# Expert weights in four column sections on one queue, and the mask moved back, in a two-layer attention and expert kernel

**Profile.** The page is one execution under the profiler, slowest core; times in us unless marked ns, Lnnn a source line. Parts: engine busy times, 40 slices in busy tenths (PEclk is TensorE's granted clock), DMA queues, the critical chain, the costliest instruction groups (busy, mean ns, idle before and its releaser), DMA issues. The chain is left out here.

```text
span 131.9 us, 2908 instructions; the slowest of 8 cores (128.7 to 131.9 us)
## 1 busy us (share of the span) xinstructions
PE 118.5 (90%) x1012; PEld 100.7 (76%) x1012; DVE 76.4 (58%) x314; ACT 67.6 (51%) x199; POOL 33.9 (26%) x57
## 2 busy tenths in 40 slices
PE   7889999999999823999999999999999988998851
PEld 7878777777889611979999998999898866776430
DVE  5856597999988422261014215722831676879973
ACT  4055177899989602302000440013198587999850
POOL 8789930002600343000041000270000023024320
PEclk9999999999999995559999999999999999999998
DMA  4894797706799869269894000000000000000002
GB/s 117 160 334 157 177 217 182 203 23 140 155 250 145 303 149 332 89 138 302 167 323 167 0 5 2 0 2 0 5 0 0 0 0 5 0 5 5 0 0 80
DMA packets 8954, 14.31 MB, mean 109 GB/s; under 512 B 1804, under 2 KB 5132, under 8 KB 8940
## 3 DMA queue, kind: packets, MB, share of 16 engines
q1 hardware_dynamic: 8188, 12.23, 34.2%
q0 software_dynamic: 416, 1.45, 4.8%
q10 hardware_dynamic: 336, 0.45, 1.1%
HBM read 11.24 MB, written 2.87 MB: 107 GB/s over the span
## 5 line engine op out<-in xcount | busy, mean ns | idle before, releaser
L643 ACT ACTIVATE rel<-sm,mx 128x256 f32<-128x256 f32 (+1 forms) x48 | 24.4, 553 | 5.2 <-DVE mx L793 5.1
L793 DVE CUSTOM_DVE_ANT_0 sm<-PS,rel 128x256 f32<-128x256 f32 x32 | 17.9, 617 | 0.7 <-issue 0.7
L945 PE MATMUL PS<-w,w_mem 128*128 128x128 f32 x128 | 16.1, 282 | 0.0
L945 PE MATMUL PS<-rel,w_mem 128*128 128x128 f32 x128 | 15.6, 278 | 0.0
L945 PEld LDWEIGHTS PS<-w,w_mem 128*128 128x128 f32 x128 | 15.3, 196 | 0.2
L1076 PE MATMUL PS<-const_mem,rel 128*128 128x128 f32 x80 | 13.3, 296 | 2.4 <-issue 1.3
L492 POOL TENSOR_TENSOR rs<-rs,minus_half 128x1 f32<-128x1 f32 x10 | 5.9, 586 | 36.7 <-DVE rs L718 36.5
L945 PEld LDWEIGHTS PS<-rel,w_mem 128*128 128x128 f32 x128 | 14.9, 192 | 0.1
L586 ACT ACTIVATE wt<-PS 128x512 f32<-128x512 f32 (+1 forms) x21 | 11.5, 564 | 6.1 <-PE PS L1076 5.9
L1076 PEld LDWEIGHTS PS<-const_mem,rel 128*128 128x128 f32 x80 | 10.1, 166 | 4.4 <-issue 2.7
L793 DVE CUSTOM_DVE_ANT_0 sm<-PS,mask_add 128x256 f32<-128x256 f32 (+1 forms) x32 | 9.6, 353 | 5.5 <-issue 5.5
(11 more groups left out here) (177 smaller groups left out, 222.5 us busy)
## 6 DMA issues: line engine op xcount, KB each, us to landing
w_mem<-in_w SPq DMA_DIRECT2D x6, 512.0 KB, 6.3
w_mem<-in_w POOLq DMA_DIRECT2D x2, 512.0 KB, 12.4
wf_mem<-in_wf SPq DMA_DIRECT2D x1, 1024.0 KB, 13.8
band<-w_scr SPq DMA_DIRECT2D x4, 192.0 KB, 3.6
late_mem<-in_late SPq DMA_DIRECT2D x1, 768.0 KB, 14.5
rel<-e_scr SPq DMA_DIRECT2D x4, 158.0 KB, 3.8
w_scr<-w SPq DMA_DIRECT2D x8, 79.0 KB, 2.0
w_scr<-rel SPq DMA_DIRECT2D x8, 79.0 KB, 3.7
```

Source lines behind the costliest of these rows:

```text
L643: ins = A.activation(dst, sm[:, n % S_RING, i, 0:nk], ACT.Exp, bias=mx[:, a, h:h + 1], scale=-1.0, accum_out=sums[:, a, h:h + 1])
L793: ins = V.tensor_tensor_reduce(out=sm[:, n % S_RING, i, 0:nk], in0=bank(n % S_RING)[:, i * S:i * S + nk], in1=added, scale=1.0, scalar=3.0 ...
L945: ins = TE.matmul(dst, lhsT, rhs, start=i == 0, stop=i == len(pairs) - 1, **kw)
```

**Starting point.**

| | us |
|---|---|
| median of 3 runs | 133.89 (132.79 to 146.86) |
| the profiled execution, its own time | 133.69 |
| its span, slowest core (core 5) | 131.9 |
| spans of the cores | 128.7 to 131.9 |
| TensorE matmul busy | 118.5 (90%) |
| VectorE, ScalarE, GpSimd busy | 76.4, 67.6, 33.9 |
| mean granted TensorE clock, cores | 0.957 to 0.970 |
| DMA | 8954 packets, 14.31 MB, mean 109 GB/s |

**Reference program.**

```python
x = x + L0_xattn(layernorm(x), ctx, ctx)      # 16 heads, logits += q . rel_k[clip(k - q, -16, 16)], out += w . rel_v
x = x + L0_ffn(layernorm(x))                  # 4 experts, below
x = x + L1_xattn(layernorm(x), ctx, ctx)      # 16 heads, causal, and attention_mask
x = x + L1_ffn(layernorm(x))                  # ternary weight, activations rounded to 8 bits

def L0_ffn(x):                                # x: 256 tokens x 256
    expert_idx = argmax(x @ W_router, axis=-1)
    h = gelu(einsum('th,ehi->tei', x, W1) + b1)          # W1: 4 x 256 x 1024
    y = einsum('te,tei->ti', one_hot(expert_idx, 4), h) @ Wo + bo + x
    return layer_norm(y, gamma, beta)
```

**Patch.** W1 comes from the host packed as four sections, each of 256 columns of all experts (1 MB), which `up` waits for one after another. Each section is loaded in two pieces of 512 KB, 4 KB to a packet, all by SyncE, with pieces standing between the hops of tile 1. The first late weights and `bo` move from GpSimd's queue to SyncE's, ahead of the pieces. `read_band(0)` comes ahead of `write_probs(1)`. The bias parts are copied before the loads of `rel1`; the mask is loaded last, and GpSimd handles it after the power of tile 1's norm.

```diff
--- before.py
+++ after.py
@@ -53,8 +53,8 @@
 CENTRED_AT = 26
 FREE_BANK = 2
 WIDE = (BIT_EPS / 127.0) ** 2
-PARTS_LOADED = (2, 4, 6, 8)
-EXPERTS_BY_POOL = PARTS_LOADED[0]
+SECTIONS, PIECES = 4, 2
+SECTION = E * C * I // SECTIONS
 WAIT_FOR_QUERIES = 1
 
 
@@ -144,7 +144,7 @@
     scores 24, scores 25, scores 26, scores 27, scores 28, probs_T 27, scores 29, scores 30, scores 31, probs_T 30, probs_T 31
 """)
 POOL_ORDER = steps("""
-    ffn_stats 0, gelu 0, ffn_stats 1, ffn_out 0, l1_stats 0, l1_in 0, gelu 2, ffn_out 1, l1_stats 1, l1_in 1, scores 26, x3_stats 0, x3_stats 1
+    ffn_stats 0, gelu 0, ffn_stats 1, mask 0, ffn_out 0, l1_stats 0, l1_in 0, gelu 2, ffn_out 1, l1_stats 1, l1_in 1, scores 26, x3_stats 0, x3_stats 1
 """)
 
 NORM_KIND = {"ffn_stats": 1, "ffn_out": 2, "l1_stats": 3, "x3_stats": 4}
@@ -185,7 +185,7 @@
 
 
         w1_mem, wf_mem = sb("w1_mem", [P, E * C * I]), sb("wf_mem", [P, IC * D])
-        w1, wf = w1_mem[:, :].rearrange("p (e c i) -> p e c i", e=E, c=C), wf_mem[:, :].rearrange("p (i d) -> p i d", i=IC)
+        w1, wf = w1_mem[:, :].rearrange("p (n e c i) -> p n e c i", n=SECTIONS, e=E, c=C), wf_mem[:, :].rearrange("p (i d) -> p i d", i=IC)
         setup_at, pack_at = {}, {}
         for mem, packs_there, at in ((w1_mem, SETUP_PACKS, (E - 1) * C * I), (wf_mem, CONTEXT_PACKS, 0)):
             for pack, cols in packs_there.items():
@@ -330,7 +330,7 @@
         pack_loaded = {n: sem(f"pack_{n}_loaded") for n in (*SETUP_PACKS, "k", *CONTEXT_PACKS)}
         b1_ready, b1_zeroed, b1_split, oh_zeroed = sem("b1_ready"), sem("b1_zeroed"), sem("b1_split"), sem("oh_zeroed")
         b1_loaded, mask_loaded, wf_loaded = sem("b1_loaded"), sem("mask_loaded"), sem("wf_loaded")
-        w1_started, w1_loaded = sem("w1_started"), [sem(f"w1_loaded{half}") for half in range(2)]
+        w1_loaded = [sem(f"w1_loaded{section}") for section in range(SECTIONS)]
         scr_zeroed, stored = [sem(f"scr_zeroed{t}") for t in range(T)], sem("stored")
         band_written = [sem("band_written0_low"), sem("band_written0_high"), sem("band_written1")]
         rel_loaded = [sem("rel_loaded0_low"), sem("rel_loaded0_high"), sem("rel_loaded1")]
@@ -386,12 +386,6 @@
                 yield g, slice(ROWS * g, ROWS * (g + 1)), slice(k, k + WIN)
 
 
-        def load_expert(engine, e, half):
-            at = slice(half * I // 2, (half + 1) * I // 2)
-            signal = w1_started if half == 0 and e < EXPERTS_BY_POOL else w1_loaded[half]
-            engine.dma_start(w1[:, e, :, at], w1_in[e][:, at].rearrange("(c p) i -> p c i", p=P)).then_inc(signal, 16)
-
-
         @block.sync
         def _(sp):
             def load_pack(n):
@@ -425,6 +419,10 @@
             sp.wait_ge(tail_made, 2 * C)
             sp.dma_start(skewed(e_scr[1]), band[:, 1, :, :, :].rearrange("p o j h -> p o (j h)")).then_inc(band_written[2], 16)
             load_pack("v")
+            sp.wait_ge(b1_zeroed, 1)
+            for i in range(PARTS):
+                sp.wait_ge(b1_split, 2 * i + 1)
+                sp.dma_start(b1_parts[ROWS * i:ROWS * i + E, :], b1_cut[:, i, :]).then_inc(b1_ready, 16)
             sp.wait_ge(zeros_made, 3)
             sp.wait_ge(rel1_zeroed, 1)
             sp.wait_ge(scr_zeroed[1], 16)
@@ -446,36 +444,38 @@
                 sp.wait_ge(w_written[u], 16 * RG)
                 sp.dma_start(band[:, t, half, :, :].rearrange("p j h -> p (j h)"), skewed(w_scr[t], half=half, halves=1)).then_inc(band_loaded[u], 16)
 
-            def load_experts(slot):
-                for section in range(PARTS_LOADED[slot], PARTS_LOADED[slot + 1]):
-                    load_expert(sp, section % E, section // E)
+            def load_experts(section, piece):
+                at, n = section * SECTION, SECTION // PIECES
+                sp.dma_start(w1_mem[:, at + piece * n:at + (piece + 1) * n], w1_in[section][:, piece * n:(piece + 1) * n]).then_inc(w1_loaded[section], 16)
             write_probs(0)
+            read_band(0)
             write_probs(1)
-            read_band(0)
             read_band(1)
+            sp.dma_start(late_mem[:, 0:LATE_FIRST], late[:, 0:LATE_FIRST]).then_inc(late_loaded[0], 16)
+            sp.dma_start(rows[:, 0, :], rows_in[0:D].partition_broadcast(P)).then_inc(rows_loaded[0], 16)
+            for section in range(2):
+                for piece in range(PIECES):
+                    load_experts(section, piece)
+            write_probs(2)
+            load_experts(2, 0)
+            read_band(2)
+            load_experts(2, 1)
+            write_probs(3)
             for half in range(2):
                 sp.wait_ge(k0_ready[half], 1)
             sp.wait_ge(q0_ready, 2)
             sp.wait_ge(pool_consts, 2)
-            load_experts(0)
-            for m in range(T):
-                sp.dma_start(mask_u8[:, m, :], tile(mask, m)).then_inc(mask_loaded, 16)
-            sp.wait_ge(b1_zeroed, 1)
-            for i in range(PARTS):
-                sp.wait_ge(b1_split, 2 * i + 1)
-                sp.dma_start(b1_parts[ROWS * i:ROWS * i + E, :], b1_cut[:, i, :]).then_inc(b1_ready, 16)
-            write_probs(2)
-            load_experts(1)
-            read_band(2)
-            write_probs(3)
+            load_experts(3, 0)
             read_band(3)
-            load_experts(2)
+            load_experts(3, 1)
             sp.dma_start(rows[:, 1:, :].rearrange("p r d -> p (r d)"), rows_in[D:].partition_broadcast(P)).then_inc(rows_loaded[1], 16)
             sp.wait_ge(v0_psum, 1)
             sp.wait_ge(k1_psum, 1)
             sp.wait_ge(v1_psum, 1)
             sp.dma_start(wf, wf_in.rearrange("(i p) d -> p i d", p=P)).then_inc(wf_loaded, 16)
             sp.dma_start(late_mem[:, LATE_FIRST:], late[:, LATE_FIRST:]).then_inc(late_loaded[1], 16)
+            for m in range(T):
+                sp.dma_start(mask_u8[:, m, :], tile(mask, m)).then_inc(mask_loaded, 16)
             for u in range(T):
                 sp.wait_ge(out_ready, u + 1)
                 sp.dma_start(tile(out, u), N2[:, u, :]).then_inc(stored, 16)
@@ -530,22 +530,10 @@
                     pool.wait_ge(b1_split, 2 * i + 1)
                     Gp.tensor_tensor(b1_sb[:, :], b1_sb[:, :], b1_cut[:, i, :], ALU.subtract).then_inc(b1_split, 1)
                     pool.wait_ge(b1_split, 2 * i + 2)
-            for written in w_written[:C]:
-                pool.wait_ge(written, 16 * RG)
-            pool.dma_start(late_mem[:, 0:LATE_FIRST], late[:, 0:LATE_FIRST]).then_inc(late_loaded[0], 16)
-            pool.dma_start(rows[:, 0, :], rows_in[0:D].partition_broadcast(P)).then_inc(rows_loaded[0], 16)
-            for e in range(EXPERTS_BY_POOL):
-                load_expert(pool, e, 0)
             pool.wait_ge(rows_loaded[0], 16)
             pool.wait_ge(xn_ready, T)
             pool.wait_ge(tail_masked, 1)
             Gp.tensor_tensor(XB[:, :, :], X[:, :, :], rows[:, BO0:BO0 + 1, :].broadcast_to([P, T, D]), ALU.add).then_inc(xb_ready, 1)
-            pool.wait_ge(mask_loaded, 16 * T)
-            Gp.tensor_scalar(mask_add[:, :, :], mask_u8[:, :, :], MASKED, None, ALU.mult).then_inc(pool_order, 1)
-            pool.wait_ge(pool_order, 1)
-            for u in range(T):
-                Gp.affine_select(out=mask_add[:, u, :], in_=mask_add[:, u, :], compare_op=ALU.is_ge, fill=MASKED,
-                                 base=TILE[u] * P, pattern=[[-1, S]], channel_multiplier=1).then_inc(mask_ready, 1)
 
 
             def add_row(dst, src, row, t):
@@ -566,6 +554,13 @@
                     add_row(XG, X1, BETA, t).then_inc(xg_ready, 1)
                     pool.wait_ge(fnT_psum, t + 1)
                     add_row(FB, FN, BF_, t).then_inc(fb_ready, 1)
+                elif step == "mask":
+                    pool.wait_ge(mask_loaded, 16 * T)
+                    Gp.tensor_scalar(mask_add[:, :, :], mask_u8[:, :, :], MASKED, None, ALU.mult).then_inc(pool_order, 1)
+                    pool.wait_ge(pool_order, 1)
+                    for u in range(T):
+                        Gp.affine_select(out=mask_add[:, u, :], in_=mask_add[:, u, :], compare_op=ALU.is_ge, fill=MASKED,
+                                         base=TILE[u] * P, pattern=[[-1, S]], channel_multiplier=1).then_inc(mask_ready, 1)
                 elif step == "l1_in":
                     pool.wait_ge(n2_ready, t + 1)
                     add_row(XB2, X2, BO1, t).then_inc(xb2_ready, 1)
@@ -1145,16 +1140,14 @@
                         pe.wait_ge(x_expert_ready, C * (t + 1))
                         pe.wait_ge(ohT_sbuf, t + 1)
                         pe.wait_ge(b1_ready, 16 * PARTS)
-                    if i == 0:
-                        pe.wait_ge(w1_started, 16 * EXPERTS_BY_POOL)
-                        pe.wait_ge(w1_loaded[0], 16 * (E - EXPERTS_BY_POOL))
-                    elif i == IC // 2:
-                        pe.wait_ge(w1_loaded[1], 16 * E)
+                    n, within = i // 2, slice(i % 2 * P, (i % 2 + 1) * P)
+                    if i % 2 == 0:
```

(6 more changed lines are left out.)

**Outcome.** The kernel now needs 3.4% more time.

| | before | after |
|---|---|---|
| median time, us | 133.38 (4 runs, 132.79 to 146.86) | 137.37 (4 runs, 137.18 to 138.75) |
| ratio | | 1.034, 95% interval 1.026 to 1.042 |
| profiled execution, its own time | 133.69 | 137.18 |
| its span, slowest core | 131.9 (core 5) | 135.4 (core 1) |
| spans of the cores | 128.7 to 131.9 | 130.3 to 135.4 |

The account below looks back on a forecast made before the run. The prediction took the kernel to be bound at the router's entry of the first token tile by a chain through GpSimd, not by TensorE. Its sum was 133.9 - 4.7 - 2.3 + 2.0 = 128.9 us, between 125.8 and 132.6.

Parts of the forecast that it names:

- the chain through GpSimd and its 4.7 us: Router's entry, first token tile: VectorE's waits for GpSimd's bias add (1.84 us) and power (2.9 of 3.59) go; tokens 4.7 us earlier.
- TensorE's clock: Transposes, router and first up product: 2.3 us more if TensorE's pause goes, where its granted clock fell to half.
- these 7 us: From the first up product to the end TensorE is nearly full, so up to 7.0 us can reach the end.
- 2 us of new waiting for the band: Second tile's band: its hops share one in-order queue with four megabytes of experts, giving back 2 us.
- the way to the other side: Hops queue behind 2 MB of experts, band after 60 us, TensorE stands 6 us or more, clock falls: about 137 us.

**Why the prediction failed.**

**The main cause.** TensorE came to the band of tile 1 over 6 us earlier, but the band, which makes its way through DRAM behind and between pieces of the expert weights, came no earlier, so TensorE stood waiting, and then its clock fell. Two steps mark the stretch: the first up product (one column block of the experts' first layer), which now ends ahead of the wait, and the relative product (the turned band times the value table) behind it. On the slowest cores before and after: the first up product starts at 58.46 and 51.98 us, the band is turned at 60.67 and 60.27 us, behind a pause of 6.3 us that had not been there, and the relative product starts at 65.11 and 67.69 us, as the products between run at half clock for a while. From there to the later transposes of tile 1 both need 45.0 us, and the last output is ready 2.8 us later than before (132.04 against 129.26 us). The wait for the last store grew from 1.4 to 2.1 us, which makes the 3.5 us of span. That accounts for the 3.5 us between the two profiled executions (133.69 and 137.18 us), and so for most of the step from 132.88 to 137.37 us between the medians. With both hops of tile 1 (its probabilities written to DRAM, its band read back) put ahead of the last two megabytes of experts in the same queue, and nothing else moved, the pause shrank to 1.8 us on the slowest core, the clock stayed up, and the kernel took 129.61 us, which is 0.977 of the time before the change. The order of pieces and hops decides between a loss and a gain.

**Right in mechanism, a little large in size: the chain through GpSimd and its 4.7 us.** The prediction said that VectorE's two waits for GpSimd would go and normed tokens come 4.7 us earlier. Both waits are gone. The tokens came at 45.9 instead of 49.6 us by the median of the cores, 3.8 us, and on core 5, whose rows it used, at 45.5 instead of 50.8 us, 5.2 us.

**Right up to the first up product: TensorE's clock.** It said that 2.3 us more would come back with the pause ahead of the router gone, 7.0 us in all. On the slowest cores the 32 weighing matmuls took 1.08 instead of 1.94 us, and the first up product started 6.5 us earlier and ran in 2.0 instead of 2.4 us.

**Wrong: that these 7 us can reach the end.** TensorE full of work is not TensorE free to move. In the trace of before, on the slowest core, the last band half was used by VectorE at 58.79 us and turned by TensorE at 60.67 us. VectorE's step takes 0.5 us of that, so had the band kept its time, no gain ahead of it could be worth more than 1.4 us there, and on core 7, where it was turned 0.5 us behind its use, nothing. With GpSimd's mask alone made later and all transfers as before, the kernel took 134.99 us, 1.010 of the time before. The step had to be bounded by the transfer and was bounded by the engine.

**Wrong: 2 us of new waiting for the band.** It was 6.3 us on the slowest core and 6.0 by the median. The prediction had both numbers for it: the band wanted at 53 to 54 us, and a round trip of 9.4 us from 49.4 us. Their difference is 5 us. It was cut to 2 with the argument that larger packets let the queue drain sooner. With the same order and 2 KB packets the band was used at 58.60 instead of 58.72 us and the kernel took 136.55 us: larger packets did not bring the band sooner. The way from the last write to the band's use grew instead, to 11.1 us on the slowest core. What did matter was three 512 KB pieces among the hops: one behind tile 1's first write, one ahead of its last write and one between that write and its read. With them moved away the band came 6.1 us earlier. The Trainium skill, DMA: Bandwidth & Descriptors, section Queues, rings and completion order, has each engine of the DMA take the descriptors of one ring in their order; by that rule a small hop behind a piece starts behind it, and the runs agree, with 3.1 us from the read's issue to the band's use without a piece ahead and 5.0 us with one.

**Missing from the sum: the clock behind the new pause.** The sum took back the old dip of the clock and priced no new one. A pause of 6.3 us made one: the two products of experts behind it took 3.73 and 2.52 us instead of 2.00 each, the transposes 1.54 instead of 0.82, and the stretch up to the relative product 7.4 instead of 4.4 us. With the pause filled by idle products TensorE needed 4.4 us there on every core, with the band as late as ever. So of the 7.8 us between the two orders of the queue, by the medians of the cores, 5.6 are the pause (6.0 against 0.4 us) and 2.0 the clock (6.5 against 4.5 us from turning the band to the relative product). The Trainium skill, TensorE: Matmul & The Clock Gate, section What's actually happening, says that the array's clock is throttled by default and released by activity; by that, work in the pause should keep the clock, and the filled pause agrees: a granted clock of 1.00 from 53 to 67.4 us and 4.4 us for the stretch, on every core. With a filler that ended before the band came the kernel took 136.03 instead of 137.37 us; on its slowest core 2.1 us of pause were left and the clock fell once more.

The sum, by what was measured on the slowest cores: 6.7 us won up to the end of the first up product, 6.3 lost in the pause, 3.0 in the clock, 0.2 in the last products and 0.7 in the last store, together 3.5 us slower. The prediction named this as the way to the other side, with 137 us, and gave a result slower by over 2% a chance of 0.06. It blamed the two megabytes of experts ahead of the hops; these were still ahead of them in the run at 129.61 us, so what turned the gain into a loss is the pieces among the hops.

**What stays open.** Why the band's landing scatters by up to 6 us over the cores of one execution (53.8 to 59.8 us where the mask alone was moved) was not tried. The wait of SyncE for tile 1's first write was 8.2 us on the slowest core, 7.6 us in the run at 129.61 us and at most 4.2 us on any core before the change. How much of it the two megabytes ahead of that write cause was not isolated, so the hops may have more to give.

**What to carry to other kernels.**

Before a gain on one chain is counted to the end, look for the next thing that joins it and read its slack: a transfer that would be ready 1.4 us before the engine comes to it caps every gain ahead of it at 1.4 us, and what it turns into a pause can cost the clock as well. In one queue, put short round trips that an engine will wait for ahead of bulk loads that have slack; moving three pieces of half a megabyte out of the hops brought the band about 2 us per piece here. Where several cores run, the slowest one counts, so removing a wait that all shared can expose a scatter it had hidden.

**What was not expected of the hardware.**

Packets of 2 or 4 KB made little difference for 4 MB of loads: 9371 against 8347 packets in all, 136.55 against 137.37 us, and the band was used at 58.60 against 58.72 us.

An idle product of 128 columns in f32 shows as two matmul records and took 0.227 us at full clock: 44 took 10.0 us and 24 took 5.5 us, where 5.5 us had been expected of 44.

After pauses of the same length the granted clock differed from core to core of one execution: with the shorter filler, 2.13 us of pause left one core's next product of experts at 2.00 us (granted clock 1.00 from 60.4 to 62.0 us) and 2.14 us left another's at 3.00 us (0.53).
